# A stationary condition, apart staging of weight parts, and a spread-out norm chain ahead of and in the first two attentions

### What does this kernel compute?

```python
def _L0_cond_ref(x, emb, W_emb, b_emb, g_norm, W_qkv, g_q, g_k, W_out):   # x 8 x 256 x 512, emb 8 x 1 x 512
    scale_shift = emb @ W_emb + b_emb                                    # W_emb 512 x 1024
    scale, shift = jnp.split(scale_shift, 2, axis=-1)
    xn = _rms_norm(x, g_norm) * (1.0 + scale) + shift
    qkv = xn @ W_qkv                                                     # 512 x 1536, 16 heads of 32
    q = _rms_norm(q, g_q)
    k = _rms_norm(k, g_k)
    logits = jnp.einsum('bhqd,bhkd->bhqk', q, k) * d ** (-0.5)
    attn = jax.nn.softmax(logits, axis=-1)
    o = jnp.einsum('bhqk,bhkd->bhqd', attn, v)
    return o + o @ W_out
x = x + _L0_ffn_ref(_L0_cond_ref(x, cond_2048[:, None, :], ...), ...)    # top 2 of 8 experts, shared expert, core
```

### What was edited?

- Condition: the transposed condition (8 columns) is the stationary operand and W_emb the moving one, 8 matmuls of 512 columns in place of 64 of 8; the 8 x 1024 result is copied out by ScalarE and VectorE in halves and transposed back by TensorE.
- Weight parts: seven stages, some of them in the parts of the resident x that are loaded later; loads of the first x come first, loads of the last four batches' x wait for the last split.
- Order: the affine step of the first x stands behind one split of a weight part; the first projection of q and k goes over its four chunks within each part; ScalarE squares the four chunks from PSUM where GpSimd did.
- The chain of row norms of batches 2 to 7 (one after the other ahead of the loop before) is cut in four parts in each of the first two attentions; the row squares of batch 3, and of 4 to 7, stand in the first attention's steps, as do the splits of the last two weight parts and the router's bias.
- The expert weights' split in the first attention (two) goes to the third and fourth.

```diff
-            stage = att[:].rearrange("p a b -> p (a b)"), qkraw[:].rearrange("p a b -> p (a b)")
+            stage = tuple(t.rearrange("p a b -> p (a b)") for t in (
+                att[:], qkraw[:], resid[:, NT - 6:NT - 3, :], resid[:, NT - 3:NT, :],
+                att[:], resid[:, NT - 8:NT - 4, :], resid[:, NT - 4:NT - 1, :]))
+            ada_row = sq[0:NB].rearrange("p a b -> p (a b)")
...
-            HALF_STEPS = [(9, 13)] + [(1, 4, 7, 10, 13, 16, 19)] * (NB - 2) + [()]
+            HALF_STEPS = [()] + [(1, 4, 7, 10, 13, 16, 19)] + [(1, 3, 6, 8, 11, 13, 16, 19)] * 2 + [(1, 4, 7, 10, 13, 16, 19)] * (NB - 5) + [()]
...
-                return b_pv if b == 0 and n % 2 == 1 else b_mm
+                return (b_mm, b_pv, b_t[0], b_a[0], b_s[0], b_s[1])[n] if b == 0 else b_mm
...
                 def load_part(n):
-                    if n >= 2:
-                        sp.wait_ge(v_wsplit.sem, n - 1 if n <= KC else n)
+                    if n >= KC:
+                        sp.wait_ge(v_wsplit.sem, (1, 3, 4)[n - KC])
...
-                load_emb(0)
-                load_emb(1)
                 load_x(0)
-                load_emb(2)
-                load_emb(3)
-                load_part(0)
-                load_part(1)
+                for c in range(KC):
+                    load_emb(c)
                 load_small()
-                load_part(2)
-                load_part(3)
+                for n in range(KC):
+                    if n < KC - 1:
+                        sp.wait_ge(d_wemb[n + 1], 16)
+                    load_part(n)
+                load_rows()
                 load_x(1)
                 load_part(4)
...
+                    if b == 0:
+                        sp.wait_ge(v_wsplit.sem, NPART)
+                        for later in range(4, NB):
+                            load_x(later)
                     store_ght(b)
...
+                def squares(n):
+                    if n >= 2:
+                        act.wait_ge(v_ss, n - 1)
+                    act.wait_ge(e_qkv, n + 1)
+                    act.activation(sq[:, n % 2, :], chunk_bank(0, n)[:], ACT.Square).then_inc(a_sq, 1)
...
                 row_squares(0)
-                for n in range(W_QKV_PARTS):
+                act.wait_ge(e_ada, KC)
+                act.activation(ada_row[:, 0:D], b_t[0][0:NB, :], ACT.Copy).then_inc(a_adarow, 1)
+                split_hi(0)
+                act.wait_ge(v_ada, 1)
+                x_affine(0)
+                for n in range(1, W_QKV_PARTS):
                     split_hi(n)
                 row_squares(1)
-                act.wait_ge(v_ada, 1)
-                x_affine(0)
+                row_squares(2)
+                split_hi(W_QKV_PARTS)
...
-                for b in range(5, NB):
-                    row_squares(b)
-                select_heads(0)
...
+                        if b == 0 and s == 0:
+                            row_squares(3)
+                        if b == 0 and s == 4:
                             split_hi(W_CORE_PARTS)
+                        if b == 0 and HEADS + 2 <= s:
+                            row_squares(s - HEADS + 2)
...
                 split_x(1)
-                split_lo(W_OUT_PARTS)
-                dve.wait_ge(a_ssx, NT)
-                rsqrt(rx[:, 2 * TB:NT], rs_b[:, 0:NT - 2 * TB], ssx[:, 2 * TB:NT], D)
...
-                        if b == 0 and s == 3:
-                            split_lo(W_CORE_PARTS)
+                        if b == 0 and s in (5, 7, 9, 11):
+                            split_lo_piece(W_OUT_PARTS, (s - 5) // 2, 4)
+                        if b == 0 and s in (12, 14):
+                            split_lo_piece(W_CORE_PARTS, (s - 12) // 2, 2)
+                        if b <= 1 and s in (2, 6, 10, 14):
+                            lo, hi = (2 * TB, 4 * TB) if b == 0 else (4 * TB, NT)
+                            dve.wait_ge(a_ssx, hi)
+                            rsqrt_part(s // 4, rx[:, lo:hi], rx_half[:, 0:hi - lo], ssx[:, lo:hi], D)
...
-                    for f in range(2 * KC):
-                        mm = pe.matmul(b_s[1][:, c * 64 + f * NB:c * 64 + (f + 1) * NB], emb_stage[c][:, f * P:(f + 1) * P],
-                                       condT[:, c, :], start=True, stop=True)
+                    for half, to in enumerate((b_t[0], b_a[0])):
+                        mm = pe.matmul(to[0:NB, :], condT[:, c, :], emb_stage[c][:, half * D:(half + 1) * D],
+                                       start=c == 0, stop=c == KC - 1)
                     mm.then_inc(e_ada, 1)
-                for n in range(6):
+                pe.wait_ge(a_adarow, 1)
+                pe.wait_ge(v_adarow, 1)
+                for f in range(2 * KC):
+                    mm = pe.transpose(b_s[1][:, f * NB:(f + 1) * NB], ada_row[:, f * P:(f + 1) * P], ident[0:NB, 0:NB])
+                mm.then_inc(e_adaT, 1)
+                for c in range(KC):
+                    for n in range(4):
+                        qkv(0, n, c)
+                for n in range(4, 6):
                     for c in range(KC):
                         qkv(0, n, c)
                 x_T(1)
```

More of the change, by code:

```diff
@@ L214, in adaln_moe_program @@
             rx = sb("rx", [P, NT])
+            rx_half = sb("rx_half", [P, NT - 4 * TB])
             cond_row = sb("cond_row", [NB, D])
@@ L250, in adaln_moe_program @@
             d_cond, d_small, d_wemb = sem("d_cond"), sem("d_small"), [sem(f"d_wemb{c}") for c in range(KC)]
-            d_w = [sem("d_w0"), sem("d_w1")]
+            d_rows, d_w = sem("d_rows"), [sem(f"d_w{n}") for n in range(KC)]
             p_const = sem("p_const")
@@ L256, in adaln_moe_program @@
             a_ssx, a_table = sem("a_ssx"), Sem(sem("a_table"))
-            e_condT, e_ada = sem("e_condT"), sem("e_ada")
-            v_condT, v_ada = sem("v_condT"), sem("v_ada")
+            e_condT, e_ada, e_adaT = sem("e_condT"), sem("e_ada"), sem("e_adaT")
+            v_condT, v_ada, a_adarow, v_adarow = sem("v_condT"), sem("v_ada"), sem("a_adarow"), sem("v_adarow")
+            a_sq = sem("a_sq")
             v_xs, e_xT, a_xaff, v_xT = sem("v_xs"), sem("e_xT"), sem("a_xaff"), sem("v_xT")
@@ L347, in _ @@
                 sp.dma_start(cond_row[:], cond).then_inc(d_cond, 16)
-                load_emb(0)
-                load_emb(1)
                 load_x(0)
-                load_emb(2)
-                load_emb(3)
-                load_part(0)
-                load_part(1)
+                for c in range(KC):
+                    load_emb(c)
                 load_small()
-                load_part(2)
-                load_part(3)
+                for n in range(KC):
[3 more added lines that the diff above has]
+                load_rows()
                 load_x(1)
                 load_part(4)
-                for b in range(2, 5):
-                    load_x(b)
+                load_x(2)
+                load_x(3)
                 load_part(5)
-                for b in range(5, NB):
-                    load_x(b)
                 load_part(6)
@@ L450, in _ @@
                         pool.wait_ge(a_mm, 6 * b + n + 1)
-                        if 4 * b + n >= 2:
+                        if b >= 1:
                             pool.wait_ge(v_ss, 4 * b + n - 1)
-                        pool.tensor_tensor(sq[:, n % 2, :], qkraw[:, n, :], qkraw[:, n, :], ALU.mult).then_inc(p_sq, 1)
+                            pool.tensor_tensor(sq[:, n % 2, :], qkraw[:, n, :], qkraw[:, n, :], ALU.mult).then_inc(p_sq, 1)
                         if n % 2 == 0:
-                            if n == 0 and b == 0:
+                            if b == 0:
                                 pool.wait_ge(v_ada, 2)
-                            pool.wait_ge(p_sq, 4 * b + n + 1)
+                            else:
+                                pool.wait_ge(p_sq, 4 * (b - 1) + n + 1)
                             q = qkraw[:, n, :].rearrange("p (h d) -> p h d", d=DH)
@@ L475, in row_squares @@
                         i = b * TB + t
-                        if i >= 8:
-                            act.wait_ge(a_ssx, i - 7)
-                        act.activation(stacks[:, i % 8, :], resid[:, i, :], ACT.Square,
+                        if i >= 2:
+                            act.wait_ge(a_ssx, i - 1)
+                        act.activation(junk[:, i % 2, :], resid[:, i, :], ACT.Square,
                                        accum_out=ssx[:, i:i + 1]).then_inc(a_ssx, 1)
                 def split_hi(n):
-                    act.wait_ge(d_w[n % 2], 16 * (n // 2 + 1))
+                    act.wait_ge(d_w[n % KC], 16 * (n // KC + 1))
                     if n == W_QKV_PARTS:
@@ L544, in _ @@
                 row_squares(0)
-                for n in range(W_QKV_PARTS):
+                act.wait_ge(e_ada, KC)
[4 more added lines that the diff above has]
+                for n in range(1, W_QKV_PARTS):
                     split_hi(n)
                 row_squares(1)
-                act.wait_ge(v_ada, 1)
-                x_affine(0)
```

(81 more changed lines are left out.)

32 lines of the change are left out of this document (16 added, 16 removed).

### Where does the old version spend its time?

How to read it: one execution, slowest core, us unless ns; L and a number is a source line. 1 busy time by engine, 2 the same in 40 slices (tenths; PEclk the granted TensorE clock), 3 DMA queues, 4 the chain that set the end, 5 groups by cost and what they waited for, 6 DMA issues and landing times. The chain is left out here.

```text
span 836.0 us, 14942 instructions
## 1 busy us (share of the span) xinstructions
PE 761.7 (91%) x5393; PEld 688.7 (82%) x5393; DVE 559.2 (67%) x1312; ACT 408.8 (49%) x739; POOL 169.7 (20%) x176
## 2 busy tenths in 40 slices
PE   7569999999999999999999999888788999999998
PEld 7448898888888988888888888787787889999865
DVE  3778757858866876885886795764744454554786
ACT  2584465565465456457446556443443344344411
POOL 0314102122131221201302213002200111170430
PEclk9989999999989999999999999899999999999999
DMA  7549203313321332231340321901647686641143
GB/s 258 179 146 362 86 1 139 114 64 119 106 86 70 114 127 76 102 126 51 114 146 37 134 102 51 365 13 58 208 151 246 232 277 222 219 138 52 56 139 120
DMA packets 50670, 113.01 MB, mean 135 GB/s; under 512 B 5521, under 2 KB 25386, under 8 KB 47666
## 3 DMA queue, kind: packets, MB, share of 16 engines
q1 hardware_dynamic: 38802, 78.38, 26.5%
q0 software_dynamic: 6096, 28.32, 9.9%
q10 hardware_dynamic: 5712, 5.51, 1.9%
HBM read 62.37 MB, written 49.82 MB: 134 GB/s over the span
## 5 line engine op out<-in xcount | busy, mean ns | idle before, releaser
L950 PE MATMUL ps_pv<-v_rows,att 128*128 128x96 f32 x1024 | 135.9, 278 | 8.2 <-ACT att L536 7.3
L950 PEld LDWEIGHTS ps_pv<-v_rows,att 128*128 128x128 f32 x1024 | 127.8, 196 | 12.5 <-ACT att L536 7.9
L717 DVE TENSOR_REDUCE rowmax<-ps_s 128x2 f32<-128x512 f32 x128 | 87.8, 688 | 34.4 <-PE ps_s L905 34.3
L536 ACT ACTIVATE att<-ps_a 128x512 f32<-128x512 f32 x128 | 75.3, 593 | 58.4 <-PE ps_a L930 58.2
L838 PE MATMUL ps_mm<-early,xt_or_ght 128*128 128x512 f32 x180 | 81.8, 454 | 17.3 <-DVE xt_or_ght L651 13.2
L454 POOL TENSOR_TENSOR sq<-qkraw 128x512 f32<-128x512 f32 x32 | 35.3, 1105 | 272.2 <-ACT qkraw L514 272.1
L1346 DVE CAST hid_hi<-hid_f 128x256 fp32r<-128x256 f32 x118 | 35.4, 300 | 72.9 <-ACT hid_f L1274 72.0
L840 PE MATMUL ps_mm<-early,xt_or_ght 128*128 128x512 f32 x180 | 71.7, 398 | 0.0
L839 PE MATMUL ps_mm<-early,xt_or_ght 128*128 128x512 f32 x180 | 71.7, 398 | 0.0
L169 POOL DMA_INDIRECT slots_scratch<-gh_tok,slot_idx x32 | 39.3, 1227 | 151.0 <-DVE slot_idx L161 143.7
L930 PE MATMUL ps_a<-stacks 100*128 100x256 f32 x256 | 59.2, 313 | 1.5 <-DVE stacks L778 1.1
(11 more groups left out here) (323 smaller groups left out, 2009.2 us busy)
## 6 DMA issues: line engine op xcount, KB each, us to landing
split_scratch<-half_split SPq DMA_DIRECT2D x44, 512.0 KB, 2.9
half_src<-in_e_w SPq DMA_DIRECT2D x40, 256.0 KB, 3.2
ring_late<-split_scratch POOLq DMA_DIRECT2D x9, 1024.0 KB, 5.1
early<-split_scratch POOLq DMA_DIRECT2D x7, 1024.0 KB, 5.1
y_scratch<-gh_tok SPq DMA_DIRECT2D x1, 6400.0 KB
early<-split_scratch SPq DMA_DIRECT2D x6, 1024.0 KB, 13.0
gh_tok<-slots_scratch SPq DMA_DIRECT2D x21, 256.0 KB, 2.7
y_scratch<-y_slots ACTq DMA_DIRECT2D x21, 256.0 KB, 3.2
```

Of the source, the lines that this page charges most:

```text
L536: act.activation(att[:, h % 4, :], b_a[h % 2][:], ACT.Exp).then_inc(a_exp, 1)
L717: dve.tensor_reduce(rowmax[:, (h // HG) % 2, :, h % HG], b_s[h % 2][:].rearrange("p (t k) -> p t k", t=TB), AX.X, ALU.max).then_inc(v_max, 1)
L950: mm = pe.matmul(b_pv[:, o:o + PVW], att[:, h % 4, k * SEQ + t * P:k * SEQ + (t + 1) * P], v_rows[:, k, h * VW:h * VW + PVW], start=k == 0 ...
```

### How fast was the old version?

| | before |
|---|---|
| time, median of 3 (lowest to highest) | 838.24 us (837.49 to 848.55) |
| profiled execution: its time, its span | 837.8 us, 836.0 us |
| TensorE matmul busy | 761.7 us, 91% |
| VectorE busy | 559.2 us, 67% |
| ScalarE busy | 408.8 us, 49% |
| GpSimd busy | 169.7 us, 20% |
| TensorE busy in 0:10, 10:20, 20:30, 30:40, 40:50, 50:60 us | 5.75, 10.00, 0.23, 9.08, 10.00, 2.88 us |
| TensorE busy in 60:70, 70:80, 80:90, 90:100 us | 7.27, 10.00, 10.00, 9.35 us |

### What did the forecast say?

TensorE waits for a ScalarE, VectorE and load chain before the first attention, then is nearly always busy. 10.5 us gained less 4.5 given back (squares 2.5, loads 1, VectorE 1), 6 to 7 net: 831 us, 824 to 837.

### Faster or slower?

Run time went down by 0.58%.

| | before | after |
|---|---|---|
| time, median of 19 runs each (lowest to highest) | 841.40 us (835.88 to 851.04) | 834.99 us (830.52 to 840.52) |
| ratio to before, 95% interval | | 0.9942 (0.9918 to 0.9967) |
| profiled execution: its time, its span | 837.8 us, 836.0 us | 831.15 us, 829.4 us |
| TensorE matmul busy | 761.7 us | 757.2 us |
| VectorE, ScalarE busy | 559.2, 408.8 us | 560.4, 410.2 us |

The ratio leaves out the runs over 1.5% above the fastest of their kernel, three of the kernel before and none after, while the medians of the table, 6.4 us apart, are of all runs. By the ratio the kernel is faster by 0.58%, 4.9 us (2.8 to 6.9). Three views of the profile after answer to the rows of before.

The account below looks back on a forecast made before the run.

Parts of the forecast that it names:

- The first projection starts some 9 us earlier.: Ahead of the first attention: affine factors at about 17 us, first projection at 21 to 22 instead of 30.92.
- The factors were expected at 17 us: Condition stage: the affine factors, at 22.0 us before, were to end at about 17.
- The first stack moves to 45, the first scores by about 10.5 us.: Up to the first attention: first stack from 54.65 to about 45 us; lead at the first scores summed to 10.5.
- The 1 us more between the first stack and the first scores: Between first stack and first scores: squares, a weight split and a norm chain leave, gaining about 1 us more.
- VectorE's moved chains cost 1 us.: First attention: weight splits and the norm chain among VectorE's maxima may give back another 1 us.
- The squares in the tail cost 2.5, late loads 1.: First attention's tail: eight row squares on ScalarE give back about 2.5 us, late loads maybe 1 more.
- The late loads as the strongest way to no gain: First attention's tail: late loads hold ScalarE's exponentials, VectorE's chains stall each head; 14 us given back means 842.
- 6 to 7 us net: Up to the first attention's end: 10.5 us gained less 4.5 given back.

### Why was the prediction right in kind and off in its sum?

The main cause of the measured outcome, 4.9 us faster (0.9942, 0.9918 to 0.9967): the chain ahead of the first attention is shorter, so the first scores come at 52.9 instead of 62.1 us in the profiled executions (53.5 to 55.3 in four more with the same code up to there), and about half of that is given back later, in the tail of the first attention and by an eighth expert weight split in the third and fourth.

- **"The first projection starts some 9 us earlier."** Right in mechanism, 8.2 measured (30.92 to 22.69; 6.6 to 7.9 in the four more). With only the first x's affine step and its split put back behind the weight splits, the projection moved to 26.55 and the first scores to 56.70; the whole time, 1.0016 of before (0.9960 to 1.0071), does not tell that kernel from the changed one beside it, 0.9955 (0.9903 to 1.0007). The factors were expected at 17 us and came at 18.7, which accounts for what was missing. One count was wrong: the trace's 64 matmul instructions of 8 columns became 16 of 512, two for each matmul of the program, so 32 matmuls became 8.
- **"The first stack moves to 45, the first scores by about 10.5 us."** 46.6 and 9.1 us: the late factors again, carried along. The 1 us more between the first stack and the first scores came (7.4 us before, 6.3 after).
- **"VectorE's moved chains cost 1 us."** On balance nothing was lost between the first and the last scores: 31.5 us before, 31.2 after. But the two expert weight splits had left the same stretch; with them put back it took 33.0, with a wait of 1.3 us for VectorE. What the chains cost by themselves was not tried.
- **"The squares in the tail cost 2.5, late loads 1."** The stretch from the last scores to the Gelu table grew by 3.4 us, 16.6 to 20.0, the sum foretold, but not made as foretold. With the squares cut to 64 columns it took 18.0, and two variants with whole squares took 18.4 and 18.7. So the squares cost under 1 us; a fall of the clock, to 0.83 over 94 to 104 us, cost some 1.5 more in the changed kernel (3 when it was run once more); 1.4 us stay unexplained. That the size came out is luck.
- **The late loads as the strongest way to no gain.** The mechanism is real, and its size changes from execution to execution: ScalarE waited 0.5 us for one of these loads in the first profile of the changed kernel, but 2.0 us when the same kernel was run once more, where TensorE then waited 1.6 us for an exponential and the tail took 21.7 us in place of 20.0. With the expert weight splits put back into the first attention, the loads were issued 5.7 us later than in the first profile, ScalarE waited 2.25 us for one, and the tail took 22.0.
- **The step that failed: the sum stopped at the first attention.** It held that behind the start of that attention only a stall could show, and then had no term for the stall that the change itself makes: the two expert weight splits that move to the third and fourth attentions stood at nothing, though the diff shows them at steps 1 and 3. Two steps behind a split the shared tile is not free yet: ScalarE waits 2.7 to 3.3 us for the landed store, the next stack's copy stands behind it, TensorE waits 1.6 and 2.2 us, and its clock often falls behind the gap. (Three steps behind, in the kernel before, ScalarE waits 2.2 and 2.6 us, and TensorE not at all for that copy.) The two attentions took 69.3 and 68.8 us, where 65.9 is what the fourth takes before and the third takes with the splits put back: 6.3 us together. In the profiles only 2.9 of them show, as the lead falls from 5.3 to 2.4 us over the fourth attention, because the kernel before lost 3.4 us of its own to a fall of the clock in its third. The moved splits alone, in the kernel before, made it slower (1.0108, 1.0044 to 1.0171), with 6.6 us more in these two attentions.

Up to the end of the first attention the sum came out, 6 to 7 us net against a lead of 6.1, in part by luck: 1.4 us less was gained than summed, and 1.5 less given back, in other places than foretold. The forecast of 831 us, 7.2 less than before and the upper end of that net, was thus too large against the 4.9 measured; the missing term is that of the eighth splits. It is larger than the 2.3 us that it has to explain, and single executions differ by falls of the clock of about 3 us, so the terms do not close to the last microsecond.

Why then not put the splits back? The kernel with the change and the old places of the splits took 0.9947 of the time before (0.9897 to 0.9998), the same as the changed one within the intervals: the third and fourth attentions fell to 65.9 and 67.0 us, and the first took 3.8 us longer, by the low half of a split ahead of a stack's copy on VectorE and, in its tail, with loads that came late. By the time measured neither place is better.

What an eighth split costs apart from the clock shows in two variants that leave it in its place, the one with short squares and the one with the affine step put back. In their fourth attention TensorE waits the same 1.6 us, the granted clock stays at 1.00, and the attention takes 67.6 us: 1.7 more than 65.9. With a fall of the clock behind the wait it took 68.8 and, in the changed kernel once more, 70.0. With the split at the end of the attention instead, the stall moved behind the last head (1.8 and 2.4 us), and the ratio, 0.9978 (0.9936 to 1.0021), does not tell it from the changed kernel.

What stays open: why the clock falls behind such a wait in one execution and not in another. Whether the condition's new form gained by itself, or by the earlier load of x beside it, was not tried.

### What carries over to other kernels?

When a change frees a stage by moving work elsewhere, cost the place it goes to as carefully as the place it leaves: here, work through a shared tile needed a full round of copy, store and landing between two uses, and in a list kept in order everything behind the second use waited with it. Read the lead at a mark that recurs in every stage (here a table load), before against after: it shows in which stage a gain is given back. What stood between the first load and the first projection was on the path in this kernel: look there first, and let only what the next matmul needs stand ahead of it.

### What did the runs show of the hardware?

The same wait does not always cost the same. Four executions have an eighth split at the same place in the fourth attention, and behind it the same wait of TensorE, 1.6 us. In two of them the granted clock stayed at 1.00 and the attention took 67.6 us; in the other two it fell, to a mean of 0.98 and 0.95, and the attention took 68.8 and 70.0.

Nor does the clock always rise again at the same time. The kernel before and its variant with the moved splits have the same waits of TensorE ahead of the first scores (4.6, 2.4 to 2.5 and 0.9 us), and both work at 1.2 GHz over 58 to 60 us (0.50 granted). In the first the granted clock is 1.00 from 62 us on, in the second 0.50 until 66; over 60 to 70 us they have 0.92 and 0.67.

Over its 19 runs the changed kernel's time follows its mean granted clock on the whole: 830.5 us at 0.973, 840.5 at 0.965. The Trainium skill ("TensorE: Matmul & The Clock Gate", "What's actually happening") says of the ramp at a kernel's start that the number of matmuls run at the low clock varies from run to run of the same kernel; the rows above show such a difference in the middle of one, between executions with the same code there. So part of a difference of half a per cent between two single profiles can be such chance. That stalls of 1 to 2 us widen the spread of a kernel's runs is not shown: the kernel before, without the eighth splits, spread wider (835.9 to 851.0 us) than the changed one (830.5 to 840.5).
